# Two 128-node groups per step in the stage between two attention layers and in the output stage

## What was changed

Both stages take two groups of 128 in a step: 25 steps (`TWOS`) where there were 49, the last with one group. Every buffer gets a second group's room, DVE, ACT and POOL instructions run over both groups at once (256, 264 or 512 columns where they had 128, 132 or 256), while PE's matmuls, the batch statistics and the final norm stay one for each group, twice per step. PSUM: wide results in banks 0 to 3, narrow ones in 4 and 5, transposes in 6 and 7. The chained waits inside `emit` were counts on one semaphore and are now one semaphore for each result. Orders in the steps are set anew:

```diff
+def two_rolled(eng, step):
+    for g in (0, 1, 2):
+        step(g, g % 2, TWOS - 1 - g)
+    with eng.Fori(1, (TWOS - 5) // 2) as pair:
+        step(pair * 2 + 1, 1, TWOS)
+        step(pair * 2 + 2, 0, TWOS)
+    for g in range(TWOS - 4, TWOS):
+        step(g, g % 2, TWOS - 1 - g)
+
+def size(g):
+    return NW - 2 * g if isinstance(g, int) and g == TWOS - 1 else 2
...
+def edge_terms(pool, m, layer, of, g, n, out):
+    web = repeat(m["web"][layer][:, :].rearrange("p (h c) -> p h c", h=HEADS).unsqueeze(1), 1, n)
+    return pool.tensor_tensor(heads_of(out[:, 0:n, :]), web, by_head(of.share, g, n), ALU.mult)
... project_stage, POOL
-            def step(g, k, had, left):
+            def step(g, k, left):
                 if left >= 2:
                     base(g + 2, k)
+                if not early(g, 2):
+                    split_low(g - 3, 1 - k)
                 if not early(g, 1):
                     split_rest(g - 2, k)
-                    split_low(g - 2, k)
... project_stage, DVE
                 dve.wait_ge(projected, g + 1)
                 if not early(g, 1):
+                    dve.wait_ge(rested, g - 1)
                     dve.wait_ge(pairs_out[k], turns(g, k, 16))
-                    dve.wait_ge(left_over, 2 * (g - 1))
-                spread_rows(dve, chain, m, 1, g, wide_out(k), narrow_out(k), query[k], pairs[k])
-            def step(g, k, had, left):
-                if had:
-                    emit(g - 1, 1 - k)
+                dve.tensor_tensor(query[k][:, 0:n, :], wide[:, :, 0:QW], bias(0, QW), ALU.add).then_inc(queried, 1)
+                dve.tensor_tensor(pairs[k][:, 0:n, :], wide[:, :, QW:PROJ], bias(QW, PROJ), ALU.add).then_inc(paired, 1)
...
+            def step(g, k, left):
                 if left >= 2:
                     mix(g + 2, k)
+                if not early(g, 0):
+                    emit(g - 1, 1 - k)
... project_stage, ACT
-            def step(g, k, had, left):
+            def step(g, k, left):
                 copy_cols(g, k)
-                if had:
-                    split_high(g - 1, 1 - k)
                 if left >= 2:
                     raise_rows(g + 2, k)
-                if not early(g, 1):
-                    split_mid(g - 2, k)
+                if not early(g, 2):
+                    split_mid(g - 3, 1 - k)
+                if not early(g, 0):
+                    split_high(g - 1, 1 - k)
... project_stage, PE
+                for j in range(size(g)):
+                    project_wide(pe, m, 1, col[k][:, j, :], bank[2 * k + j])
+                    last = project_narrow(pe, m, 1, col[k][:, j, :], bank[4 + k][:, j * FEAT:(j + 1) * FEAT])
+                last.then_inc(projected, 1)
... output_stage, SP
-                if left >= 2:
-                    load(g + 2, k)
-                if had:
-                    store(g - 1, 1 - k)
+                if left >= 1 and not early(g, 0):
+                    load(g + 1, 1 - k)
+                if not early(g, 1):
+                    store(g - 2, k)
... output_stage, DVE
                 if not early(g, 1):
-                    dve.wait_ge(normed, g - 1)
+                    dve.wait_ge(normed, 2 * (g - 1))
...
-            def step(g, k, had, left):
-                join(g, k)
-                if had:
-                    invert(g - 1, 1 - k)
+            def step(g, k, left):
                 if left >= 2:
                     value(g + 2, k)
+                if not early(g, 0):
+                    invert(g - 1, 1 - k)
+                join(g, k)
+                if not early(g, 0):
+                    scale(g - 1, 1 - k)
                 count(g, k)
-                if had:
-                    scale(g - 1, 1 - k)
                 mean(g, k)
```

More of the change, by code:

```diff
@@ L1827, in turn @@
                     pe.wait_ge(col_there, g - 1)
-                pe.transpose(bank[4 + k][:, 0:P], row[k][:, :], ident[:, :]).then_inc(turned, 1)
+                for j in range(size(g)):
+                    last = pe.transpose(bank[6 + k][:, j * P:(j + 1) * P], row[k][:, j, :], ident[:, :])
+                last.then_inc(turned, 1)
             def out(g, k):
@@ L1832, in out, with step @@
                 if not early(g, 1):
-                    pe.wait_ge(emitted, PROJECT_STEPS * (g - 1))
-                project_wide(pe, m, 1, col[k][:, :], wide_out(k))
-                project_narrow(pe, m, 1, col[k][:, :], narrow_out(k)).then_inc(projected, 1)
-            def step(g, k, had, left):
+                    pe.wait_ge(skipped, g - 1)
+                for j in range(size(g)):
+                    project_wide(pe, m, 1, col[k][:, j, :], bank[2 * k + j])
+                    last = project_narrow(pe, m, 1, col[k][:, j, :], bank[4 + k][:, j * FEAT:(j + 1) * FEAT])
+                last.then_inc(projected, 1)
+            def step(g, k, left):
                 if left >= 1:
@@ L1842, in _ @@
             turn(0, 0)
[L1843 removed]
+            two_rolled(pe, step)
 def output_stage(nc, m):
@@ L1902, in total, with step @@
                     pool.wait_ge(joined, g - 1)
-                pool.tensor_tensor(sums[k][:, :], values[k][:, :], edges[k][:, :], ALU.add).then_inc(summed, 1)
-            def step(g, k, had, left):
+                pool.tensor_tensor(sums[k][:, 0:n, :], values[k][:, 0:n, :], edges[k][:, 0:n, :], ALU.add).then_inc(summed, 1)
+            def step(g, k, left):
                 if left >= 1:
@@ L1919, in root @@
             def root(g, k):
-                act.wait_ge(meant, g + 1)
-                act.activation(std[k][:, :], mv[k][:, 1:2], ACT.Sqrt, bias=m["epst"][:, :]).then_inc(stdev, 1)
+                n = size(g)
+                act.wait_ge(meant, 2 * g + n)
+                act.activation(std[k][:, 0:n, :], mv[k][:, 0:n, 1:2], ACT.Sqrt, bias=m["epst"][:, :]).then_inc(stdev, 1)
             def norm(g, k):
@@ L1926, in norm, with step @@
                     act.wait_ge(stored[k], turns(g, k, 16))
-                act.activation(rows[k][:, :], res[k][:, :], ACT.Identity, bias=shift[k][:, :], scale=rstd[k][:, :]
-                               ).then_inc(normed, 1)
-            def step(g, k, had, left):
-                if had:
+                for j in range(size(g)):
+                    act.activation(rows[k][:, j, :], res[k][:, j, :], ACT.Identity, bias=shift[k][:, j, :],
+                                   scale=rstd[k][:, j, :]).then_inc(normed, 1)
+            def step(g, k, left):
+                if not early(g, 0):
                     norm(g - 1, 1 - k)
                 root(g, k)
-            rolled(act, NW, step)
-            norm(NW - 1, (NW - 1) % 2)
+            two_rolled(act, step)
+            norm(TWOS - 1, (TWOS - 1) % 2)
         @block.vector
```

203 lines of the change are left out of this document (120 added, 83 removed).

## The computation

```python
def _tconv(x, src, dst, ea, Wq, bq, Wk, bk, Wv, bv, We, Ws, bs):
    q, k, v = (x @ Wq + bq), (x @ Wk + bk), (x @ Wv + bv)     # (n, H=4, C=32)
    e = ea @ We
    alpha = einsum(q[dst], k[src] + e) / sqrt(C)
    ex = exp(alpha - segment_max(alpha)[dst])
    w = ex / (segment_sum(ex)[dst] + 1e-16)
    out = segment_sum((v[src] + e) * w)                       # (n, 128)
    return out + x @ Ws + bs
h = relu(_tconv(x, ...layer 1...))
h = relu(_tconv(h, ...layer 2...))
out = layernorm(x + h)
```

## Baseline

| | us |
|---|---|
| median of three runs (lowest, highest) | 3176.05 (3173.78, 3176.91) |
| the profiled execution's own time | 3172.33 |
| its span, first to last instruction | 3170.6 |
| `project_stage` in it, first to last instruction | 1814.1 to 1955.3 |
| `output_stage` in it | 3079.3 to 3170.6 |

### One profiled run, no edit

The page is one execution under the profiler, slowest core; times in us unless marked ns, Lnnn a source line. Parts: engine busy times, 40 slices in busy tenths (PEclk is TensorE's granted clock), DMA queues, the critical chain, the costliest instruction groups (busy, mean ns, idle before and its releaser), DMA issues. The chain is left out here.

```text
span 3170.6 us, 67561 instructions
## 1 busy us (share of the span) xinstructions
PE 2151.8 (68%) x14712; PEld 1749.9 (55%) x14713; DVE 1992.5 (63%) x5388; ACT 1192.8 (38%) x3723; POOL 1948.9 (61%) x2306
## 2 busy tenths in 40 slices
PE   5556999974777776667776585576667766666640
PEld 3434899963566665555665443455555655555530
DVE  5555222234777777777776654577777777777766
ACT  1000455532444444444443432244444444444443
POOL 3600122237777777777777256777777777777727
PEclk6556899985666666666666566566666667767655
DMA  7789211124444444444444212444444444444522
GB/s 217 224 250 272 82 36 38 38 77 131 132 130 131 130 126 132 131 131 131 127 131 113 26 48 88 132 132 131 132 132 132 131 125 133 132 130 126 111 30 74
DMA packets 276049, 384.84 MB, mean 121 GB/s; under 512 B 121804, under 2 KB 207772, under 8 KB 275676
## 3 DMA queue, kind: packets, MB, share of 16 engines
q0 software_dynamic: 80768, 220.05, 24.9%
q1 hardware_dynamic: 145628, 163.04, 16.3%
q10 hardware_dynamic: 49536, 0.55, 0.9%
HBM read 360.42 MB, written 23.02 MB: 121 GB/s over the span
## 5 line engine op out<-in xcount | busy, mean ns | idle before, releaser
L1352 POOL DMA_INDIRECT wide<-kv,a_source x1664 | 1622.6, 975 | 512.7 <-issue 475.5
L1387 PE MATMUL psum<-wide,a_hot 128*128 128x136 f32 x3328 | 766.3, 397 | 143.0 <-DVE acc L1587 142.1
L1376 PE MATMUL psum<-wide,a_hot_t 128*128 x4992 | 650.8, 280 | 240.6 <-DVE a_product L1504 211.4
L1387 PEld LDWEIGHTS psum<-wide,a_hot 128*128 128x128 f32 x3328 | 654.9, 283 | 190.7 <-DVE acc L1587 116.9
L1376 PEld LDWEIGHTS psum<-wide,a_hot_t 128*128 128x128 bf16 x4992 | 518.6, 117 | 383.3 <-issue 298.6
L1587 DVE TENSOR_TENSOR acc<-acc,psum 128x136 f32 x1664 | 487.9, 293 | 263.8 <-issue 50.4
L1453 ACT ACTIVATE a_hot<-iota_n,a_spot 128x128 f32<-128x128 f32 x1664 | 526.7, 390 | 35.5 <-PE psum L1387 35.4
L1504 DVE TENSOR_TENSOR a_product<-psum,wide 128x512 f32<-128x512 f32 x416 | 286.7, 689 | 368.7 <-DMA wide<-kv,a_source 228.6
L1445 ACT ACTIVATE a_edge_q<-psum 128x16 f32<-128x16 f32 x416 | 76.6, 184 | 1108.5 <-PE psum L1387 981.5
L1457 ACT ACTIVATE a_hot<-a_hot,ones 128x512 f32<-128x512 f32 x416 | 300.2, 722 | 13.5
L1507 DVE TENSOR_REDUCE a_score<-a_product 128x16 f32<-128x512 f32 x416 | 286.2, 688 | 14.2
(11 more groups left out here) (263 smaller groups left out, 2399.2 us busy)
## 6 DMA issues: line engine op xcount, KB each, us to landing
acc<-in_edge_attr SPq DMA_DIRECT2D x344, 192.0 KB, 3.5
a_place<-places SPq DMA_DIRECT2D x104, 512.0 KB, 3.8
wide<-kv,a_source POOLq DMA_INDIRECT x1664, 3.2
kv<-acc SPq DMA_DIRECT2D x49, 128.0 KB, 1.7
kv<-p_pairs SPq DMA_DIRECT2D x49, 128.0 KB, 1.7
c_node<-drec ACTq DMA_DIRECT2D x344, 1.5 KB
a_cut<-breaks SPq DMA_DIRECT2D x208, 8.1 KB
acc<-in_x SPq DMA_DIRECT2D x49, 64.0 KB
```

Of the source, the lines that this page charges most:

```text
L1352: pool.indirect_dma_start(out=ring[:, at.b, n, :], out_offset=None, in_=kv[:, :], in_offset=bass.IndirectOffsetOnAxis(ap=source[at.b][:, n ...
L1376: last = pe.matmul(query_out(q)[:, t, :], hot_t[:, b, q * QUAD + t, :], rows, start=(s == 0), stop=(s == SPLIT - 1), skip_group_check=True)
L1387: last = pe.matmul(sum_out(q, t), hot[q % 2][:, t, :], ring[:, (at.b + back) % 2, q * QUAD + t, LEAD:KV], start=True, stop=True, skip_grou ...
```

## Expected

Rings through the engines, none full in `project_stage`, were taken to bound both stages: 2.73 us a step there, 1.72 in `output_stage`. Savings of 22.3 + 19.6 = 41.9 took 3176.05 to 3134 us; range 3121 to 3153, main case 3127 to 3142.

## Timing with the edit

The edit saved 1.2% of the run time.

The changed kernel takes 3134.88 us (median of four runs, 3129.06 to 3139.25), the kernel before 3176.14 (four runs): ratio 0.9875, 95% interval 0.9863 to 0.9887. The forecast was 3134. The total is right; two of the terms behind it are not, and a third that was set at nothing, the layer between the two stages, is 7 us. The profiled run of the changed kernel has a span of 3130.8 us, 39.8 less than the 3170.6 of before.

What follows compares the result with a forecast made beforehand.

Steps and rivals of the forecast that it cites:

- two of the terms behind it: Savings forecast by stage: 22.3 us in `project_stage`, with its filling and emptying, and 19.6 us in `output_stage`, at 2.61 a turn.
- a third that was set at nothing: Attention layer 2, between the two changed stages: no change in time was counted; the forecast was wrong if it moved.
- the ring: `project_stage`, POOL to DVE to ACT to POOL: 4.37 us plus 0.12 for collisions, 4.5 a turn instead of 5.56 to 5.6.
- the turns at both ends: `project_stage`, filling and emptying: first query about 1824.9 instead of 1821.6, last three steps 3.3 us each, tail 5.0.

Runs made afterwards that it cites:

- e_both: Changed kernel with ACT's middle part ahead of the relu and DVE's value product moved earlier in `project_stage`, and `o_inverse` in PSUM: 3107.86 us, ratio 0.9779.
- e_value_early: Changed kernel with DVE's value product for g+3 moved directly behind the sum of g+2 in `project_stage`: 3132.03 us, ratio 0.9858.
- e_inverse: Changed kernel with `output_stage`'s table `o_inverse` held in PSUM instead of SBUF: 3129.1 us, ratio 0.9851.
- e_one_group: Changed kernel's new orders and waits in both stages, but one group of 128 nodes a step: 3195.7 us, ratio 1.0058 to the kernel before.
- e_act_order: Changed kernel with one exchange in ACT's order in `project_stage`, middle part of g-3 ahead of the relu of g+2: 3107.09 us, ratio 0.9779.
- e_old_orders: Changed kernel's two groups a step in both stages, but with the orders of the kernel before: 3141.93 us, ratio 0.9895.

## Review

### What to carry to other kernels

Doubling a step's size pays by the fixed part of each instruction on the ring; price the ring's links for it, but count apart the turns at both ends in which some links are missing, and then ask of each link whether its place in an engine's order is needed: here one exchange on ACT brought 27 us, nearly as much as the whole change had brought in that stage (31). Compare every stage by its bounds in the traces, the unchanged ones too: 68 idle instructions at the end of one stage cost 8 us in the next. Where DVE and POOL must work side by side, let DVE's instruction take one operand from PSUM; where it can't, look in the rows for what it meets, since `e_both` lost by the move that `e_value_early` gained by.

### What the hardware showed

- Two instructions on DVE and POOL that read all their tensors from SBUF hold each other up: 0.43 becomes 0.75 to 0.91 on DVE, 0.69 becomes 0.87 to 0.94 on POOL at 256 columns. One operand of DVE's product in PSUM ended it for that pair: 0.42 and 0.72 side by side (`e_inverse`).
- The granted clock in 1835 to 1890 did not follow PE's busy time but rose, by and large, as the turns got shorter: 0.52 at 6.09 us for 256 nodes (`e_one_group`, 45.2 of 55 us busy), 0.59 at 5.64 (before, 45.9), 0.75 at 4.54 (after, 39.7), 1.00 at 3.11 (`e_act_order`, 42.9). One pair is out of order: 0.87 at 4.36 (`e_value_early`), 0.80 at 4.29 (`e_old_orders`).
- 68 idle instructions in one stage lengthened the gathers of the next from 975 to 985 ns on average, over 832 of them, in a layer whose instructions, tensor addresses and data are the same.
